# A recurrent scan's start: an earlier signal for its free banks, and a later start for the second step's keys

## The edit

ScalarE's two signals that the scan's banks are free (`s_O`) move out of `scalar` into a function of their own. It is called behind a wait for the last `compact`, ahead of the last four copies. GpSimd's second `open_gpsimd` call waits for VectorE's last pair of the second half instead of the last pair of the first half.

```diff
             steps.open_gpsimd(pool, 0)
-            pool.wait_ge(s_inv, SMALL + FORMED[0][-1])
+            pool.wait_ge(s_inv, SMALL + FORMED[0][-1] + FORMED[1][-1])
             steps.open_gpsimd(pool, 1)
@@
             compact(slice(CT + CT // 2, SUB), slice(0, CT), x_sum[1])
+            act.wait_ge(s_tc, 4)
+            steps.open_scalar(act)
             for n in range(8, 12):
                 back(n)
             act.wait_ge(s_bke, 12)
@@
-    def scalar(act):
+    def open_scalar(act):
         for f in range(2):
             act.sem_inc(s_O[f], 1)
 
+    def scalar(act):
         def stage(u, b, first):
```

More of the change, by code:

```diff
@@ L2250 @@
     tensor: object
+    open_scalar: object
     scalar: object
@@ L2453, in vector @@
             dve.wait_ge(s_stat, NT)
-    return Scan(sync, open_gpsimd, gpsimd, tensor, scalar, vector)
+    return Scan(sync, open_gpsimd, gpsimd, tensor, open_scalar, scalar, vector)
 def pool_dma_semaphores(nc, ctx, tag):
```

## The computation

```python
def step(S, inp):
    g, a_t, b_t, k_t, v_t, q_t = inp
    bS = jnp.einsum('bhk,bhkv->bhv', b_t, S)
    S = jnp.exp(g)[..., None] * S + a_t[..., None] * bS[:, :, None, :] + k_t[..., None] * v_t[:, :, None, :]
    o = jnp.einsum('bhk,bhkv->bhv', q_t, S)
    return (S, o)
_, o = jax.lax.scan(step, S0, seq)
...
x = x + 0.5 * _L0_ffn_ref(_layernorm(x, axis=-1), L0_ffn_w1, L0_ffn_w2, L0_ffn_router_w)
x = x + _L0_attn_ref(_layernorm(x, axis=-1), ...)
x = x + 0.5 * _L0_ffn_ref(_layernorm(x, axis=-1), L0_ffn_w1, L0_ffn_w2, L0_ffn_router_w)
```

## The kernel as it stood

| what | value |
|---|---|
| time, median of 3 runs (lowest to highest) | 1901.42 us (1901.41 to 1907.58) |
| the profiled execution's own time | 1891.56 us |
| its span | 1889.7 us |
| granted TensorE clock over the span | 0.925 |
| TensorE busy | 1597.0 us (85%) |
| VectorE busy | 1127.1 us (60%) |
| ScalarE busy | 775.5 us (41%) |
| GpSimd busy | 754.5 us (40%) |

### Its profile

One profiled execution on the slowest core, in us unless ns is written; L12 is line 12 of the kernel. 1 busy time (PEld: TensorE's weight loads), 2 busy tenths in 40 slices (PEclk: granted clock), 3 DMA queues, 4 the chain that ended last, 5 costly groups with the idle time before them and its releaser, 6 DMA issues. The chain is left out here.

```text
span 1889.7 us, 69215 instructions
## 1 busy us (share of the span) xinstructions
PE 1597.0 (85%) x26524; PEld 1309.4 (69%) x26525; DVE 1127.1 (60%) x3424; ACT 775.5 (41%) x1805; POOL 754.5 (40%) x944
## 2 busy tenths in 40 slices
PE   5499999999577888778887888877885999999995
PEld 5499999999335565355653656545564999999994
DVE  7547344444366786777777777777865447344442
ACT  2143333333266334573345743456433343333331
POOL 2454422222154651556514555236552124422221
PEclk9999999999779898799987898879988999999998
DMA  9563423232200200001000020000101743333234
GB/s 306 181 177 81 82 47 50 45 50 45 67 4 7 69 22 23 3 7 69 23 23 3 8 68 23 23 2 8 46 23 68 235 105 70 77 64 51 45 50 111
DMA packets 84233, 116.23 MB, mean 62 GB/s; under 512 B 12952, under 2 KB 74464, under 8 KB 82016
## 3 DMA queue, kind: packets, MB, share of 16 engines
q1 hardware_dynamic: 56224, 76.27, 13.2%
q0 software_dynamic: 27360, 37.80, 11.4%
q10 hardware_dynamic: 544, 0.86, 0.2%
HBM read 64.87 MB, written 54.21 MB: 63 GB/s over the span
## 5 line engine op out<-in xcount | busy, mean ns | idle before, releaser
L1059 POOL DMA_INDIRECT x<-ffn_yout,ffn_place x142 | 222.6, 1568 | 531.8 <-DVE ffn_yout L991 447.0
L997 DVE TENSOR_TENSOR ffn_inner<-ffn_inner,ffn_bank 128x512 f32<-128x512 f32 x142 | 97.8, 689 | 353.6 <-PE ffn_bank L871 351.2
L871 PE MATMUL ffn_bank<-ffn_tileT,ffn_gate_now 128*128 128x128 f32 x2272 | 280.0, 277 | 0.0
L871 PE MATMUL ffn_bank<-ffn_tileT,ffn_up_now 128*128 128x128 f32 x2272 | 277.8, 276 | 0.0
L952 ACT ACTIVATE ffn_inner<-ffn_bank 128x512 f32<-128x512 f32 x142 | 84.8, 597 | 459.4 <-PE ffn_bank L871 459.4
L881 PE MATMUL ffn_bank<-ffn_w,ffn_inner 128*128 x1136 | 268.9, 380 | 1.7 <-DVE ffn_yout L991 1.7
L871 PEld LDWEIGHTS ffn_bank<-ffn_tileT,ffn_gate_now 128*128 128x128 f32 x2272 | 268.3, 194 | 0.1
L871 PEld LDWEIGHTS ffn_bank<-ffn_tileT,ffn_up_now 128*128 128x128 f32 x2272 | 266.1, 193 | 0.0
L881 PEld LDWEIGHTS ffn_bank<-ffn_w,ffn_inner 128*128 128x128 f32 x1136 | 205.0, 190 | 24.4 <-issue 2.5
L814 ACT COPY ffn_gate_now<-ffn_w 128x1024 f32 x142 | 148.4, 1045 | 29.5 <-issue 21.9
L814 DVE COPY ffn_up_now<-ffn_w 128x1024 f32 x142 | 99.3, 700 | 54.7 <-issue 43.3
(11 more groups left out here) (570 smaller groups left out, 3222.2 us busy)
## 6 DMA issues: line engine op xcount, KB each, us to landing
ffn_w<-in_w1t_dram SPq DMA_DIRECT2D x16, 1024.0 KB, 5.1
ffn_tile<-xs SPq DMA_DIRECT2D x122, 130.0 KB, 2.1
ffn_w<-in_w2t_dram SPq DMA_DIRECT2D x16, 512.0 KB, 6.1
pass_a_sb<-x SPq DMA_DIRECT2D x24, 256.0 KB, 2.8
ffn_x<-in_x_dram SPq DMA_DIRECT2D x16, 256.0 KB, 5.3
x<-ffn_x SPq DMA_DIRECT2D x16, 256.0 KB, 6.4
x<-pass_a_sb SPq DMA_DIRECT2D x12, 256.0 KB, 2.1
xs<-ffn_empty SPq DMA_DIRECT2D x23, 130.0 KB, 3.0
```

The lines of the kernel that those rows point to most:

```text
L871: t = pe.matmul(bank[:, i * P:(i + 1) * P], half_now[half][b][:, k, i * P:(i + 1) * P], rowsT[b][:, k * P:(k + 1) * P], start=(k == 0), st ...
L997: dve.tensor_tensor(inner[b][:, :], inner[b][:, :], p_u[b][:, :], ALU.mult).then_inc(s_act, 1)
L1059: pool.indirect_dma_start(total, bass.IndirectOffsetOnAxis(ap=place[b][:, 0:1], axis=0), yout[b][:, :], None, compute_op=ALU.add).then_inc ...
```

## Measured

Run time stayed within half a per cent, down by 0.44%.

The changed kernel takes 1892.65 us (median of 7 runs, 1891.19 to 1895.73), the kernel before in the same comparison 1901.41 us (7 runs, 1897.25 to 1907.58). The ratio is 0.9956 with a 95% interval of 0.9941 to 0.9970: 8.4 us saved, give or take about 3.

The account below looks back on a forecast made before the run. The prediction took TensorE's waits at the seam between inversion and scan, once in each of four passes, as what the change acts on. Sum: 2 x 0.85 + 0.7 + 3 x 0.35 = 3.5 us off 1901.42, so 1898 us, range 1891 to 1903.

Parts of the forecast that it names:

- TensorE's wait of 1.10 us for the signal goes, and ScalarE's copies leave about 0.7 us of it: Last pass, before the scan's first products: the wait goes; ScalarE's copies, moved an estimated 0.2 us later, leave 0.7 us saved.
- Half of that is lost in the first three passes, since the loads set the end of a stall there: TensorE's stall, 2.17 us in the third pass, may swallow the earlier start; half of 0.7 us counted, 3 x 0.35.
- The last pass, which has no such loads, shows no such stall: Last pass: without loads of the next rows TensorE shows no such stall, so the full 0.7 us was counted there.
- The collision of GpSimd's second key stage with VectorE costs 0.85 us in two passes; in the first and third it lies at the first stage, which stays: VectorE's last terms: an addition takes 1.85 us beside GpSimd, 0.55 alone; TensorE's 0.85 us wait saved in second and last passes.
- The moved stage may collide with the start of the scan: Strongest counter-case: collision with VectorE's first transpose and additions costs about 1.3 us per pass, stall swallows earlier start; about 1905 us.

## Looking back

### Why the range held and the sum was less than half of the gain

The main cause: TensorE no longer waits 1.10 us in every pass for ScalarE's signal that the banks are free, and the scan kept all of it. In the second and the last pass, whose first steps hold none of the stalls told below, the stretch from TensorE's last transpose to the end of the first step took 4.69 us instead of 5.82 and 5.81; with the earlier signal alone it took the same 4.69. For four passes that is 4.5 us, an estimate from these two. GpSimd's stage that forms the second step's keys, moved behind VectorE's last pair, gave 3.1 us more in the trace.

In the first and third pass the same stretch gained 2.55 and 3.34 us, 3.6 us beyond that estimate, since a stall in the first step shrank as well. The earlier signal let TensorE start the scan ahead of the loads of the next rows, which also start at its last transpose. A block of instructions of 16,384 bytes, fetched during the first step, had started 2.00 and 2.47 us after the first products, behind those loads; it now starts 0.57 and 0.99 us after them, and the stalls of 1.67 and 2.17 us are gone or 0.23 us. The signal alone showed the same, and with nothing changed but the loads held back by 17 us the stalls fell to 0.68 and 0.46 us. How much of the 3.6 us is left at the end is not shown: 1.7 us went again up to the end of the fourth step, and over the same steps the traces of the kernel before and of the one with the keys moved alone, whose scan code is the same, differ by 2.2 us.

The range held by its width and not by its working: the saving was 2.4 times the forecast, and 1892.65 us lies near the lower end of a range of 12 us. Point by point, against the forecast of 3.5 us (1898 us, measured 1892.65, ratio 0.9956):

- *TensorE's wait of 1.10 us for the signal goes, and ScalarE's copies leave about 0.7 us of it.* Right at the second products, too little behind them. From the last transpose to the second products each pass takes 1.87 us instead of 2.51, 0.64 us less, and TensorE now waits 1.06 us for those copies. But this wait takes the place of a gap of 0.31 us between the halves of the second products and of slower third products (1.12 us, now 0.88, in the last pass), and at the end of the first step 1.1 us is gained. The term should have been 1.1 us in each pass. The new wait moved ScalarE's last copies out of the banks by 0.3 us, where 0.2 was estimated, and the copy that TensorE waits for by 0.1.
- *Half of that is lost in the first three passes, since the loads set the end of a stall there.* This step failed, and in its sign. The loads did lengthen the stall, but through the fetch that it waits for, and the earlier start moved that fetch out from behind them. No part of the wait was lost up to the end of the first step, and 3.6 us came on top in the first and third pass. On balance 1.7 us went again up to the end of the fourth step; the first pass alone gave back 1.5. There the changed kernel has a stall of 1.28 us at the second step's second products, where the kernel before shows none, and the granted clock over the second to fourth step was 0.77 instead of 0.96: TensorE's clock fell from 2.4 to 1.2 GHz as the first step's stall ended before, and 1.7 us behind the second step's stall after, and stayed there longer. The traces do not separate the two.
- *The last pass, which has no such loads, shows no such stall.* This reading was off. Its first step shows none, but the kernel before stood 0.58 and 1.25 us in its second step, with no loads of the next rows in that pass (the two rows below). So the loads lengthen such stalls, but they are not what makes them.

```profile
1370.90 0.49 PE L2345 MATMUL at_bank<-end_ng,at_S 32*32 32x48 f32 x27 [0.58 <-issue]
...
1374.64 0.86 PE L2362 MATMUL at_bank<-end_pr,end_ng 32*32 32x48 f32 x31 [1.25 <-issue]
```

- *The collision of GpSimd's second key stage with VectorE costs 0.85 us in two passes; in the first and third it lies at the first stage, which stays.* The mechanism was right, the count and the size were not. With the keys moved alone, the stage up to TensorE's last sum took 3.8 us less for the four passes, the first and third among them; in the changed kernel it took 3.1 us less: 1.1 us each in the second and last pass, 0.9 in the third, and 0.1 in the first, which kept an addition of 1.67 us. The 1.70 us should have been 3.1 to 3.8.
- *The moved stage may collide with the start of the scan.* It did not: it ran in VectorE's idle time, and the transpose that begins beside its last operation took 0.45 us as before.

The later keys alone gave 2.1 us (ratio 0.9989, 0.9974 to 1.0003), the earlier signal alone 4.7 us (0.9975, 0.9962 to 0.9988), 6.8 us together, and both gave 8.4 us; the intervals allow the two to simply add, and do not show that they do.

What the Trainium skill says of the two mechanisms: its page "SBUF — State Buffer", section "SBUF: two separate sides", has VectorE and GpSimd share one pair of ports under an exclusive lock, with the loser blocked for the other's whole instruction. The traces agree that one of the two waits for the other: the same addition of 128x384 took 0.55 us without GpSimd and 1.85 us beside it, and in the third pass the loss went to VectorE in the kernel before (an addition of 1.60 us and a copy of GpSimd of 0.29) and to GpSimd with the later keys alone (0.88 and 0.76 us). They do not agree that it is for one instruction: the 1.30 us lost by that addition is more than any single instruction of GpSimd beside it took, the longest 0.61 us, and the measurement decides. The page "Runtime: NRT & Kernel Launch", section "Instruction fetch mechanics", has the sequencer fetch its code in blocks of 16 KiB on a DMA queue of its own, a crossing being "mostly hidden". The block size agrees with the packets of 16,384 bytes; hidden they were not here, with stalls of 1.67 and 2.17 us, and the measurement decides.

### What to carry to other kernels

A wait that stands in every pass can be worth its full length even where another wait takes its place: here 0.64 us of 1.10 showed at the next products and 1.1 us at the end of the step, so such a gain is best counted at the end of the step.

A stall that the profile puts down to nothing ("issue"), on an engine that enters new code, is worth holding against the packets of the instruction queue: where loads of data start at the same signal, let the engine go first or let the loads wait, if they are not needed soon. Holding 1 MB of loads back by 17 us gave 4.7 us here (1.9 to 7.6) with one line. Work of GpSimd beside two-input additions of VectorE on the critical path is better put into VectorE's next idle time, and its price counted in every pass, since which engine loses varies from pass to pass.

### What the runs showed of the hardware

- A block of code takes long from the start of its packet to TensorE's next product: 2.40 and 3.14 us beside the loads (first and third pass before), 2.38 and 2.18 us with the loads held back. The packet itself took 0.93 to 1.60 us of that. With the keys moved alone, again beside the loads, it was 2.40 and 2.47 us. So the loads delayed the packet's start in all four cases, by 0.5 to 1.4 us, and lengthened what follows clearly in one of the four, by almost 1 us.
- The share of a run ahead of the recurrence moved by 12.7 us between five profiled executions of kernels whose first mixture is the same (line 1412 first at 490.99 us before, at 503.74 us with the keys moved alone). A difference of some us between two profiled ends says nothing here; stages have to be compared from their own starts.
- It stays open why VectorE lost less often against the first stage of keys once the second had been moved away (once in 8 passes, before in 7 of 12), though that stage begins first.
